# Expert units of a vision tower: both halves of a batch in one unit, the third hidden tile through four 64-row products, three PSUM banks per up product

## The diff under test

A unit is now one pair on all 1024 tokens of a batch (16 units of six turns). Each expert has one tile of 128 hidden rows of its own, and the 42 rows left of both experts share the middle tile, from row 0 and from row 64. The down products of a unit are four of 128 rows and four of 64 rows and 64 columns, the latter one on each quarter of the array. The two experts' outputs change halves of the partitions between the first and the second 512 tokens, and the transposition at the end adds them through an identity and a swapped identity. Gate and value have three PSUM banks each (0 to 5); down products, side work and transposition share 6 and 7. The side work gets other turns, its squares and its variance copies become steps of their own, and the last pair of the last batch is added in PSUM rather than on GpSimd.

```diff
-CHUNKS = BATCH * 2
+DUOS = BATCH * EPAIRS
+DTURNS = 2 * HTILES
+TURNS = DUOS * DTURNS
+LAG = DTURNS + 2
...
-        hid = work[:, 4 * TOK:7 * TOK].rearrange("p (i t) -> p i t", i=2 * HTILES)
-        gated_y = tile(8).rearrange("p (i t) -> p i t", i=2)
-        acc = tile(0).rearrange("p (i t) -> p i t", i=2)
-        final = tile(1)[:, 0:512].rearrange("p (i b o) -> p i b o", i=2, b=4)
+        gated_y = [tile(8 - i).rearrange("p (s t) -> p s t", s=2) for i in range(2)]
+        acc = [tile(i).rearrange("p (s t) -> p s t", s=2) for i in range(2)]
+        final = tile(10).rearrange("p (i t) -> p i t", i=2)
+        last_rows = final[:, (BATCH - 1) % 2].rearrange("p (c k o) -> p c k o", c=2, k=4)
...
+        hid = ([cut(tile(4 + i // 2), i % 2) for i in range(6)]
+               + [cut(t, i) for t in (normed[:, 0, :], mix[:, 0, :], high[:, 0, :].bitcast(F32)) for i in range(2)])
...
-        side_order = [("den", LATE, 0), ("wo", 1, 0), ("wo", 1, 1), ("var", 1, 0), ("var", 1, 1), ("route", 1, 0),
-                      ("pick", 1, 0), ("pick", 1, 1), ("pick", 1, 2), ("pick", 1, 3), ("pick", 1, 4), ("back", 1, 0)]
-        moe_when = {"den0": (2, 3, 4), "wo0": (6, 6, 7), "wo1": (8, 8, 9), "var0": (11, 12, 13), "var1": (11, 12, 14),
-                    "route0": (16, 16, 17), "pick0": (18, 18, 19), "pick1": (20, 20, 21), "pick2": (22, 22, 23),
-                    "pick3": (24, 24, 25), "pick4": (26, 26, 27), "back0": (29, 30, 30)}
+        side_order = [("den", LATE, 0), ("wo", 1, 0), ("wo", 1, 1), ("sq", 1, 0), ("sq", 1, 1), ("var", 1, 0), ("var", 1, 1), ("dev", 1, 0), ("dev", 1, 1),
+                      ("route", 1, 0), ("pick", 1, 0), ("pick", 1, 1), ("pick", 1, 2), ("pick", 1, 3), ("pick", 1, 4), ("back", 1, 0)]
+        moe_when = {"den0": (7, 7, 7), "wo0": (11, 11, 10), "wo1": (11, 11, 11), "sq0": (13, 13, 13), "sq1": (13, 13, 13),
+                    "var0": (17, 17, 25), "var1": (17, 17, 25), "dev0": (18, 19, 16), "dev1": (18, 19, 17),
+                    "route0": (29, 29, 29), "pick0": (31, 31, 31), "pick1": (31, 31, 31), "pick2": (31, 31, 31),
+                    "pick3": (37, 37, 37), "pick4": (37, 37, 37), "back0": (42, 42, 42)}
...
-                    sp.dma_start(gates[CHAN * (e % 2):CHAN * (e % 2 + 1), b % 2, e // 2, :],
-                                 w_dram[e:e + 1, TOK * b:TOK * (b + 1)].broadcast_to([CHAN, TOK])
-                                 ).then_inc(gates_in[b][e // 2], 16)
+                    for c in range(2):
+                        to = (c + e) % 2
+                        sp.dma_start(gates[CHAN * to:CHAN * (to + 1), b % 2, e, :],
+                                     w_dram[e:e + 1, TOK * b + HALF * c:TOK * b + HALF * (c + 1)].broadcast_to([CHAN, HALF])
+                                     ).then_inc(gates_in[b][e // 2], 16)
...
-            for k in range(CHUNKS):
-                if k == 1:
-                    parts_and_base(1)
-                for q in range(1, EPAIRS):
-                    m = EPAIRS * k + q
-                    pool.wait_ge(gy_ready, m + 1)
-                    if q == 1 and k >= 2:
-                        pool.wait_ge(fin_ready, k - 1)
-                    a = gated_y[:, 0, :] if q == 1 else acc[:, k % 2, :]
-                    if q > 1:
-                        pool.wait_ge(acc_step, 4 * k + q)
-                    pool.tensor_tensor(acc[:, k % 2, :], a, gated_y[:, m % 2, :], ALU.add).then_inc(acc_step, 1)
+            def add_up(b, q):
+
+                step = 8 * b
+                for side in range(2):
+                    u = EPAIRS * b + q
+                    pool.wait_ge(gy_ready, 2 * u + side + 1)
+                    to = acc[b % 2][:, side, :]
                     if q == 1:
-                        rows = slice(CHAN * (k // 2 % 2), CHAN * (k // 2 % 2 + 1))
-                        pool.wait_ge(base_ready, 2 * (k // 4) + k % 2 + 1)
-                        pool.wait_ge(acc_step, 4 * k + 1)
-                        pool.tensor_tensor(acc[rows, k % 2, :], acc[rows, k % 2, :], cut(H[rows, k // 4, :], k % 2),
-                                           ALU.add).then_inc(acc_step, 1)
+                        if b >= 2:
+                            pool.wait_ge(fin_ready, b - 1)
+                        pool.wait_ge(acc_step, step + side)
+                        pool.tensor_tensor(to, gated_y[(u - 1) % 2][:, side, :], gated_y[u % 2][:, side, :], ALU.add).then_inc(acc_step, 1)
+                    else:
+                        pool.wait_ge(acc_step, step + 2 * q + side)
+                        pool.tensor_tensor(to, to, gated_y[u % 2][:, side, :], ALU.add).then_inc(acc_step, 1)
+
+
+            def add_base(b):
+
+                rows = slice(CHAN * (b % 2), CHAN * (b % 2 + 1))
+                pool.wait_ge(base_ready, 2 * (b // 2) + 2)
+                for side in range(2):
+                    pool.wait_ge(acc_step, 8 * b + 2 + side)
+                    to = acc[b % 2][rows, side, :]
+                    pool.tensor_tensor(to, to, cut(H[rows, b // 2, :], (side + b) % 2), ALU.add).then_inc(acc_step, 1)
+
+            for b in range(BATCH):
+                for q in range(1, EPAIRS if b + 1 < BATCH else EPAIRS - 1):
+                    add_up(b, q)
+                    if q == 1:
+                        add_base(b)
+                        if b == 0:
+                            pool.wait_ge(acc_step, 4)
+                            parts_and_base(1)
...
+                act.activation(silu1[:, n % 4, :], ps[:, n % 3, :], ACT.Silu).then_inc(silu_ready, 1)
+                if n > EPAIRS * DTURNS and n % (EPAIRS * DTURNS) == LAG + 4:
+                    rows_out(n // (EPAIRS * DTURNS) - 1)
...
+            def scale_y(u):
+                b, q = divmod(u, EPAIRS)
+                dve.wait_ge(y2_ready, u + 1)
+                dve.wait_ge(gates_in[b][q], 64)
+                if u >= 2:
+                    bb, qq = divmod(u - 2, EPAIRS)
+                    dve.wait_ge(acc_step, 8 * bb + (2, 2, 6, 8)[qq])
+                for side in range(2):
+                    dve.tensor_tensor(gated_y[u % 2][:, side, :], ps[:, 6 + side, :], gates[:, b % 2, 2 * q + side, :],
+                                      ALU.mult).then_inc(gy_ready, 1)
...
-                m, i = divmod(n, HTILES)
-                k, q = divmod(m, EPAIRS)
+                u, r = divmod(n, DTURNS)
+                c, i = divmod(r, HTILES)
+                b, q = divmod(u, EPAIRS)
                 w, t = ((wh, toks_high), (wl, toks_high), (wh, toks_low))[term]
-                return pe.matmul(ps[:, bank, :], w[rows, q, i, :], cut(t[k // 2], k % 2)[rows], start=term == 0, stop=term == 2)
+                return pe.matmul(ps[:, bank, :], w[rows, q, i, :], cut(t[b], c)[rows], start=term == 0, stop=term == 2)
 
             def up(n):
 
-                if n < total:
-                    if n % (2 * EPAIRS * HTILES) == 0:
-                        pe.wait_ge(tok_in[n // (2 * EPAIRS * HTILES)], 64)
-                    if n >= 2:
-                        pe.wait_ge(silu_ready, n - 1)
-                if n >= 3:
-                    pe.wait_ge(hid_ready, n - 2)
+                if n < TURNS:
+                    if n % (EPAIRS * DTURNS) == 0:
+                        pe.wait_ge(tok_in[n // (EPAIRS * DTURNS)], 64)
+                    if n >= 3:
+                        pe.wait_ge(silu_ready, n - 2)
+                if n >= 4:
+                    pe.wait_ge(hid_ready, n - 3)
                 for term in range(3):
-                    if n < total:
-                        mm = part(n, gate_rows, n % 2, term)
+                    if n < TURNS:
+                        mm = part(n, gate_rows, n % 3, term)
                         if term == 2:
                             mm.then_inc(h1_ready, 1)
                     if n:
-                        mm = part(n - 1, value_rows, 2 + (n - 1) % 2, term)
+                        mm = part(n - 1, value_rows, 3 + (n - 1) % 3, term)
                         if term == 2:
                             mm.then_inc(h3_ready, 1)
 
-            total = CHUNKS * EPAIRS * HTILES
-
-            def downs(m):
-
-                pe.wait_ge(hid_ready, 3 * m + 3)
-                if m >= 2:
-                    pe.wait_ge(gy_ready, m - 1)
-                for i, odd in ((0, 0), (1, 1), (1, 0), (2, 1)):
-                    rows = slice(CHAN, P) if odd else slice(0, CHAN)
-                    mm = pe.matmul(ps[rows, 4 + m % 2, :], w2[:, m % EPAIRS, i + odd, :], hid[:, (3 * m + i) % 6, :],
-                                   start=i == odd, stop=i == odd + 1)
+            def y_free(u):
+
+                if u:
+                    pe.wait_ge(gy_ready, 2 * u)
+                else:
+                    pe.wait_ge(o_out, len(HALVES))
+                for i in sides_between.get(u, []):
+                    name, a, c = side_order[i]
+                    if name == "wo":
+                        pe.wait_ge(x1_ready, 2 * a + c + 1)
+                    elif name == "var":
```

(189 more changed lines are left out.)

14 lines of the change are left out of this document (1 added, 13 removed).

## What the kernel has to compute

```python
flat = _rmsnorm(x, ln2_w).reshape(-1, Cx)
probs = jax.nn.softmax(flat @ router_w.T, axis=-1)
tp, ti = jax.lax.top_k(probs, TOPK)
tp = tp / (jnp.sum(tp, axis=-1, keepdims=True) + 1e-09)
weights = jnp.sum(tp[..., None] * jax.nn.one_hot(ti, NE, dtype=flat.dtype), axis=1)
out = jnp.zeros_like(flat)
for e in range(NE):                      # 8 experts, hidden size 170
    hh = jax.nn.silu(flat @ w1[e].T) * (flat @ w3[e].T)
    out = out + weights[:, e:e + 1] * (hh @ w2[e].T)
return x + out.reshape(Bx, Tx, Cx)
```

## Baseline

| what | number |
|---|---|
| median time of 3 runs | 471.46 us (471.1 to 477.52) |
| time of the profiled execution, its span | 470.48 us, 468.4 us |
| PE, DVE, ACT, POOL busy in the span | 397.0, 273.1, 217.2, 125.5 us |
| PE busy from 360 to 390 us, granted clock | 28.16 of 30 us, 1.00 |
| the same from 300 to 330 us | 25.00 of 30 us, 0.77 |
| down products (L1425) from 390 to 420 us | 48 records, 11.62 us busy |
| silu (L800), hidden product (L1097), gate product (L1085) | 598, 687, 690 ns each |
| sum over the pairs on GpSimd (L562) | 1280 ns each |

### One profiled run, no edit

One profiled execution on the slowest core, in us unless ns is written; L12 is line 12 of the kernel. 1 busy time (PEld: TensorE's weight loads), 2 busy tenths in 40 slices (PEclk: granted clock), 3 DMA queues, 4 the chain that ended last, 5 costly groups with the idle time before them and its releaser, 6 DMA issues.

```text
span 468.4 us, 7049 instructions
## 1 busy us (share of the span) xinstructions
PE 397.0 (85%) x2670; PEld 198.3 (42%) x2670; DVE 273.1 (58%) x458; ACT 217.2 (46%) x335; POOL 125.5 (27%) x106
## 2 busy tenths in 40 slices
PE   2999967358788699999999877878989999999994
PEld 2764422013265444544353433335444444444442
DVE  0021666823888579997986652734785555655551
ACT  1024734226530435967779877451533343333430
POOL 1009910000340112122432542215223132231422
PEclk9999988767985579999999999985999999999998
DMA  8950000200068600000000085903505217000000
GB/s 291 424 190 1 1 0 0 91 1 1 0 162 199 158 1 15 11 6 11 14 2 13 15 192 132 231 15 76 116 0 129 69 34 170 1 13 1 11 13 11
DMA packets 12972, 33.04 MB, mean 71 GB/s; under 512 B 6588, under 2 KB 6844, under 8 KB 12428
## 3 DMA queue, kind: packets, MB, share of 16 engines
q1 hardware_dynamic: 8572, 30.63, 23.8%
q10 hardware_dynamic: 4368, 1.97, 1.5%
HBM read 21.32 MB, written 1.18 MB: 48 GB/s over the span
## 4 chain that ended last, share of the span: by engine, by line
PE 58%; DVE 17%; ACT 10%; SPq 5%; issue 5%; DMA 3%; POOL 1%; POOLq 0%; DVEq 0%; ACTq 0%
PE ps L1395 12%; PE ps L1425 12%; PE ps L1134 7%; PE ps L1302 6%; PE ps L1337 5%; PE ps L1128 5%; DVE work L1097 4%; PE ps L1321 4%; SPq L350 3%; DVE small L978 2%; PE ps L1437 2%; ACT early L766 2%; PE ps L1296 2%; DMA work<-in_tok_W 2%; PE ps L1109 2%
## 5 line engine op out<-in xcount | busy, mean ns | idle before, releaser
L978 DVE TENSOR_REDUCE small<-ps 128x1 f32<-128x512 f32 (+3 forms) x160 | 91.8, 630 | 22.4 <-PE ps L1302 21.5
L800 ACT ACTIVATE early<-ps 128x512 f32<-128x512 f32 x96 | 56.5, 598 | 99.7 <-PE ps L1395 94.3
L1097 DVE TENSOR_TENSOR work<-early,ps 128x512 f32<-128x512 f32 x96 | 65.7, 687 | 53.5 <-PE ps L1395 24.4
L1395 PE MATMUL ps<-QT,KT 64*128 64x512 f32 x384 | 80.6, 431 | 15.4 <-DVE work L1097 8.6
L766 ACT ACTIVATE early<-ps 128x1024 f32<-128x1024 f32 (+3 forms) x96 | 74.5, 809 | 40.2 <-PE ps L1321 38.6
L1425 PE MATMUL ps<-work,early 128*64 128x512 f32 x256 | 63.7, 619 | 0.8 <-DVE work L1097 0.8
L562 POOL TENSOR_TENSOR work<-work 128x512 f32<-128x512 f32 x24 | 30.7, 1280 | 122.5 <-DVE work L1085 122.5
L1302 PE MATMUL ps<-KT,QT 64*128 64x512 f32 (+3 forms) x192 | 63.0, 463 | 0.3
L1395 PEld LDWEIGHTS ps<-QT,KT 64*128 64x128 f32 x384 | 39.1, 188 | 54.3 <-ACT early L800 30.3
L1134 PE MATMUL ps<-work,params 128*128 128x512 f32 (+2 forms) x104 | 47.8, 662 | 16.6 <-DVE work L871 9.9
L1321 PE MATMUL ps<-QT,KT 64*128 64x512 f32 (+3 forms) x192 | 49.0, 411 | 7.1 <-DMA QT<-placing 5.2
(11 more groups left out here) (132 smaller groups left out, 399.5 us busy)
## 6 DMA issues: line engine op xcount, KB each, us to landing
early<-routing_weights SPq DMA_DIRECT2D x32, 256.0 KB, 6.2
early<-in_x SPq DMA_DIRECT2D x2, 2304.0 KB, 17.3
early<-in_x SPq DMA_DIRECT2D x2, 2048.0 KB, 12.3
QT<-high SPq DMA_DIRECT2D x16, 128.0 KB, 2.7
QT<-high SPq DMA_DIRECT2D x8, 256.0 KB, 4.7
QT<-low SPq DMA_DIRECT2D x8, 256.0 KB, 5.0
KT<-kparts SPq DMA_DIRECT2D x12, 128.0 KB, 2.7
work<-in_rope SPq DMA_DIRECT2D x2, 512.0 KB, 4.9
```

The lines of the kernel that those rows point to most:

```text
L800: act.activation(silu1[:, n % 4, :], ps[:, n % 2, :], ACT.Silu).then_inc(silu_ready, 1)
L978: dve.tensor_reduce(dst, src, AX.X, ALU.max).then_inc(maxed, 1)
L1097: dve.tensor_tensor(hid[:, n % 6, :], silu1[:, n % 4, :], ps[:, 2 + n % 2, :], ALU.mult).then_inc(hid_ready, 1)
L1395: return pe.matmul(ps[:, bank, :], w[rows, q, i, :], cut(t[k // 2], k % 2)[rows], start=term == 0, stop=term == 2)
```

## A guess before measuring

The prediction took TensorE and its hand-over to VectorE to set the pace in the expert stage. Gains of 27 us (units), 3 us (early stretch) and 4 us (end) sum to 34 us, giving 438 us, range 428 to 451.

## Measured

The edit saved 8.4% of the run time.

The changed kernel takes 435.35 us (median of four runs, 429.91 to 438.53) against 471.75 us for the kernel before (median of four, 471.1 to 477.52): a ratio of 0.9165, with a 95% interval of 0.9041 to 0.9289. The ratio compares fast runs alone and so is not the quotient of the two medians (0.9228), and the profiled execution of the changed kernel, at 438.53 us the slowest of the four, counts as slow. Its span is 435.9 us.

The account below looks back on a forecast made before the run.

Parts of the forecast that it names:

- 27 us for the units: Expert stage: 1.7 us saved on each of 16 two-unit duos, from shorter down products and fewer waits, 27 us.
- 4 us for the end of the kernel: End of the kernel: the last GpSimd addition disappears with the 2.31 us of issue behind it, 4 us gained.
- 3 us of its own for the early part of the expert stage: Stretch up to 330 us, where side work stalls TensorE at a lowered clock: 3 us more gained.
- 4.7 us: Up products: with a third bank, TensorE waits only behind two gate products (1.4 us of VectorE); six turns instead of 5.62 us.
- 2.8 against 3.74 us: Down products of a duo: 1.87 us of 128-row products plus about 0.95 us for four 64x64 products side by side.
- the unit of 7.5 us: Expert stage: one duo, replacing two old units, was to take 7.5 us instead of 9.36.
- 2.31 us of "issue": End of the kernel: issue time behind the last GpSimd addition, expected to vanish with it, within a 4 us gain.
- the late denominators come five turns later: Stretch up to 330 us: the reason given for gaining 3 us where side work stalls TensorE.
- 0.15 us per unit: Longer output products, 128 columns for 64, were to take back about 0.15 us per duo.

## Looking back

### Why the prediction was right in its total and wrong in its parts

The time lies 2.7 us below the forecast of 438 us, and the largest term of the forecast, 27 us for the units, is where it was put. The other two terms of the sum were mis-sized, in opposite directions: 4 us for the end of the kernel, where nothing was found, and 3 us of its own for the early part of the expert stage, which gained 11 us more than its share of the forecast. The stage gained 40.8 us in the two profiled executions and began later in the changed one; that the total came so close is in part luck.

**The main cause: the third PSUM bank.** Before, a turn of up products had to wait until VectorE had multiplied the turn two before it, so six turns took 5.62 us. With two banks put back into the changed kernel it took 455.61 us instead of 435.35, which is 20.3 of the 36.4 us gained, the hand-over through VectorE (0.91 us from the end of one turn to the start of the turn after next) was back in the chain, and the stage was 19.4 us longer. With three banks six turns take 4.43 us, TensorE has no gap in 60 us of the late stage, and 0.74 us for a turn is what three pairs of products cost. The prediction had 4.7 us, since it reckoned with a wait behind VectorE's two gate products; there is none.

**The four 64-row products.** They do run on the four quarters of the array at once: all four started within 0.02 us. The down products of a whole batch take 2.89 us; done as 128-row products they took 3.59 us, and the kernel 442.04 us. The prediction had 2.8 against 3.74 us. The old figure was two separate groups, and each group pays about 0.15 us for its first pass, which one long group pays once.

**Both together.** Put back at once, the two parts made the stage 29.1 us longer (460.39 us), about the sum of one at a time. The prediction had 27 us for the unit of 7.5 us; it was 7.32 us.

**The end of the kernel: 4 us forecast, nothing found.** The prediction took 2.31 us of "issue" for time that goes with GpSimd's last addition. The timeline of before shows what lies there:

```profile
459.61 1.94 PE L1425 MATMUL ps<-work,early 128*64 128x512 f32 x8 [0.83 <-DVE work L1097]
...
461.60 0.69 DVE L1085 TENSOR_TENSOR work<-ps,early 128x512 f32<-128x512 f32 x1 [2.04 <-PE ps L1425]
462.37 1.26 POOL L562 TENSOR_TENSOR work<-work 128x512 f32<-128x512 f32 x1 [2.40 <-DVE work L1085]
```

GpSimd had added the pair before, and was waiting for the last unit's gate product. The last downs ended at 461.55 us and the span at 468.4, 6.9 us later. After the change it is 6.9 us too: before, the gate product, the addition and the turning of the sum took 0.69, 1.26 and 1.85 us; now TensorE's two groups of products take 1.98 and 1.80 us in their place. This was argued from the two traces; no run undid it.

**The early stretch: 8 us forecast (3 us of its own and 1.7 for each of its three units), 19.4 us found.** This is the first six units of before, or three of the changed kernel. With both parts undone it still took 36.1 us against 49.4 before, so some 13 us belong to neither. In the old kernel ScalarE, which changes its table twice for each of two pieces of side work (the late denominators and the variances), held TensorE up by 2.60 and 2.71 us there, and by 1.33 us at its first change of table in the stage. The second piece, and TensorE's next product:

```profile
308.46 1.28 ACT L805 ACT_TABLE_LOAD   x1
...
312.36 1.28 ACT L800 ACT_TABLE_LOAD   x1
```

```profile
314.31 0.79 PE L1395 MATMUL ps<-QT,KT 64*128 64x512 f32 x2 [2.71 <-ACT early L800]
```

The down products beside this block lasted 1.94 us (309.66 to 311.6), so for over half of its 5.2 us TensorE waited, and behind it the clock fell to half:

```profile
307.00:314.00 7.00, 4.34 (x26) 1.95 (x26) 1.38 (x2) 6.03 (x8) 0.08 (x1) 0.98 0.01 2
314.00:319.00 5.00, 3.19 (x14) 2.11 (x14) 4.64 (x7) 1.94 (x4) 2.22 (x2) 0.50 0.00 0
319.00:323.50 4.50, 4.50 (x22) 4.02 (x21) 1.60 (x2) 0.00 (x0) 4.50 (x4) 0.50 0.00 0
```

An estimate from the rows puts the 13 us together. The routing products and the wait in front of them, 3.57 and 1.50 us before, left this stretch for the next one, where they take 1.96 us. TensorE's waits for the silu on ScalarE in it were 6.6 us before and are 1.3 us with both parts undone. And the 8 us of other products that ran at half clock before lost some 4 us: a group of down products took 3.66 us there instead of 1.94. That is some 14 us, about what was found.

In the new plan both blocks begin together with a group of down products, which are longer in a unit of a whole batch. Two runs show that the place matters: with the denominators at turn 2 the kernel took 441.39 us and TensorE waited 5.16 us for a block in which ScalarE itself stood 2.21 us for a DMA; with the variances three turns later, between two groups, TensorE waited 4.4 us with a low clock behind it, and the stage was 6.0 us longer (438.93 us in all). In the changed kernel no such wait is over 1.2 us. Later side work alone, in the old units, gained nothing (471.77 us): the waits moved along. That its blocks had only 1.94 us of down products to hide behind would explain it, but was not tested.

The prediction failed at the step "the late denominators come five turns later". It saw stalls and a lowered clock, and put 3 us on one of the two blocks, whose place alone measured 6.0 us in the changed kernel. It left out the variances, whose 2.71 us of wait had the low clock behind it, and the routing that leaves the stretch. How the fewer waits split between the longer units and the single places in the plan stays open: no run had the new plan on the old units.

### What to carry to other kernels

When the chain shows an engine's short instruction between two stretches of TensorE again and again, a third PSUM bank for that hand-over can be worth more than a saving in the products: here 19.4 us against 8.6 us of stage time. Work that blocks ScalarE for several microseconds cost least here beside TensorE's longest stretch that needs nothing of ScalarE; its price elsewhere was the wait, and in the two runs that moved a block in the changed kernel a low clock behind it. Before "issue" in the chain is booked as an engine's cost, look in the timeline for what that engine was waiting for.

### What the runs showed of the hardware

With the variances three turns later, a wait of 4.4 us of TensorE was followed by 6 us at a mean granted clock of 0.77; the kernel before ran from 314 to 323.5 us at 0.50, which is the lower of its two levels, 1.2 GHz, after a wait of 2.7 us in a stretch where it had been busy for 4.34 us of 7. Not every wait had this behind it: after the 2.60 us at the denominators, TensorE ran from 294 to 300 us at 1.00. By the Trainium skill, TensorE: Matmul & The Clock Gate, section What's actually happening, the throttled clock is the default and activity releases it; the traces agree as far as each of the two low stretches named here followed a stretch with gaps.

In the changed kernel the transposition at the end of a batch has output products of 128 columns instead of 64, and eight products instead of four. The eight took 1.98 us (407.81 to 409.79 us); before, a group of four took 1.04 us (332.15 to 333.18). So the wider product cost no more than the narrow one, where the prediction had put 0.15 us per unit on it.
